# Expert stage of a routed FFN kernel: TensorE alternates by chunk between two slots' projections

**Trace summary.** The page is one execution under the profiler, slowest core; times in us unless marked ns, Lnnn a source line. Parts: engine busy times, 40 slices in busy tenths (PEclk is TensorE's granted clock), DMA queues, the critical chain, the costliest instruction groups (busy, mean ns, idle before and its releaser), DMA issues. The chain is left out here.

```text
span 209.8 us, 4134 instructions
## 1 busy us (share of the span) xinstructions
PE 159.1 (76%) x1210; PEld 116.7 (56%) x1210; DVE 134.7 (64%) x470; ACT 97.9 (47%) x158; POOL 123.7 (59%) x146
## 2 busy tenths in 40 slices
PE   7896976995978777755890006999999999999910
PEld 2453443564544444415260005999999999999900
DVE  3447799969989869896959616655555555543200
ACT  2269966684757676642830002444444444444300
POOL 3403334575685873778656803277777777777540
PEclk9999799588899969695555555899999999999995
DMA  5999400000010100010013123344421011111000
GB/s 152 308 354 306 120 3 0 12 26 13 13 44 13 39 25 25 13 41 25 25 50 93 59 68 84 81 112 98 122 67 42 27 42 40 32 40 55 15 0 0
DMA packets 15780, 14.07 MB, mean 67 GB/s; under 512 B 2172, under 2 KB 12679, under 8 KB 15760
## 3 DMA queue, kind: packets, MB, share of 16 engines
q1 hardware_dynamic: 13488, 9.60, 16.6%
q0 software_dynamic: 2272, 4.22, 6.4%
HBM read 9.07 MB, written 5.20 MB: 68 GB/s over the span
## 5 line engine op out<-in xcount | busy, mean ns | idle before, releaser
L263 POOL DMA_INDIRECT out_dram<-yo,xg x39 | 38.6, 989 | 12.2 <-issue 9.9
L236 POOL DMA_INDIRECT rows_by_expert<-row,place x32 | 37.8, 1180 | 10.9 <-issue 8.0
L329 ACT ACTIVATE hid<-gates 128x512 f32<-128x512 f32 x39 | 23.3, 598 | 40.1 <-PE gates L622 40.1
L634 PE MATMUL gates<-w,hid 128*128 x312 | 41.4, 277 | 0.0
L533 PE MATMUL T<-ones 128*128 128x512 bf16 x98 | 33.5, 494 | 7.6 <-DVE lg_x L381 6.5
L634 PEld LDWEIGHTS gates<-w,hid 128*128 128x128 f32 x312 | 37.9, 192 | 0.0
L620 PE MATMUL gates<-xh,w1h 128*128 128x128 bf16 x156 | 31.8, 228 | 0.7 <-DVE xl L518 0.6
L621 PE MATMUL gates<-xl,w1h 128*128 128x128 bf16 x156 | 31.4, 226 | 0.0
L622 PE MATMUL gates<-xh,w1l 128*128 128x128 bf16 x156 | 31.4, 226 | 0.0
L518 DVE TENSOR_TENSOR xl<-T,xh 128x128 bf16<-128x128 f32 x39 | 11.4, 291 | 29.4 <-ACT xh L333 29.2
L533 PEld LDWEIGHTS T<-ones 128*128 128x128 bf16 x98 | 11.1, 122 | 28.4 <-issue 13.4
(11 more groups left out here) (107 smaller groups left out, 300.9 us busy)
## 6 DMA issues: line engine op xcount, KB each, us to landing
xg<-rows_by_expert SPq DMA_DIRECT2D x39, 64.5 KB, 1.9
x<-in_L_attn_x_t_dram SPq DMA_DIRECT2D x8, 256.0 KB, 5.0
w<-in_L_ffn_w_dram SPq DMA_DIRECT2D x1, 2048.0 KB, 10.2
out_dram<-yo,xg POOLq DMA_INDIRECT x39, 2.3
rows_by_expert<-filler SPq DMA_DIRECT2D x8, 64.5 KB, 3.3
rows_by_expert<-row,place POOLq DMA_INDIRECT x32, 2.4
W_nat<-in_L_attn_W_dram SPq DMA_DIRECT2D x1, 192.0 KB, 2.8
gw_nat<-in_L_ffn_gate_w_dram SPq DMA_DIRECT2D x1, 4.0 KB
```

The lines of the kernel that those rows point to most:

```text
L236: pool.indirect_dma_start(rows, bass.IndirectOffsetOnAxis(place[:, b % 2, t:t + 1], 0), row[:, b * BT + t, :], None, bounds_check=last_row ...
L263: pool.indirect_dma_start(out_rows, bass.IndirectOffsetOnAxis(xg[n - 4][:, D:D + 1].bitcast(i32), 0), yo[r][:], None, bounds_check=last_to ...
L329: act.activation(hid[:, n % 3], PU[n % 3], ACT.Gelu).then_inc(s["gelu_done"], 1)
L634: ins = pe.matmul(PY[m % 3], hid[:, m % 3, c * P:(c + 1) * P], w2[:, bass.ds(w + c * D, D)], start=(c == 0), stop=(c == FC - 1))
```

**Starting point.**

| what | value |
|---|---|
| time, median of 3 runs | 212.14 us (210.71 to 212.94) |
| span of the profiled execution, first to last instruction (its own time is not given apart from it) | 209.8 us |
| TensorE matmul busy | 159.1 us (76%) |
| VectorE / ScalarE / GpSimd busy | 134.7 / 97.9 / 123.7 us |
| mean granted TensorE clock | 0.849 of full speed |
| first up projection of the expert stage starts | 128.41 us |
| last residual add (`yo`) of the expert stage starts | 199.90 us |

**Task.**

```python
def _L0_ffn_ref(x, gate_w, w1, w2):              # E = 8 experts, D = 128, F = 512
    tokens = x.reshape(-1, d)
    logits = tokens @ gate_w.T
    expert_ids = jnp.argmax(logits, axis=-1)
    dispatch = jax.nn.one_hot(expert_ids, n_experts, dtype=tokens.dtype)
    h = jnp.einsum('td,edf->etf', tokens, w1)     # up projection
    h = jax.nn.gelu(h, approximate=False)
    out_e = jnp.einsum('etf,efd->etd', h, w2)     # down projection
    out = jnp.einsum('etd,te->td', out_e, dispatch)
    return out.reshape(b, s, d)

x = x + _L0_attn_ref(_layernorm(x, axis=-1), L0_attn_W)
x = x + _L0_ffn_ref(_layernorm(x, axis=-1), L0_ffn_gate_w, L0_ffn_w1, L0_ffn_w2)
```

**Modification.** The transpose of slot n+2 moves to the front of step n, ahead of the up projection. Then one loop over the four chunks does, for each chunk, the three up products of slot n and the down matmul of slot n-2. The waits for `xl` of slot n and gelu of slot n-2 both stand ahead of the loop. `up_done` is raised after the up products of the last chunk and `down_done` after the last down matmul. No instruction is added or removed, and the other engines' programs are as they were.

```diff
             for n in FFN_STEPS:
-                if is_slot(n):
-                    w = first_channel[n]
+                if is_slot(m := n + 2):
+                    wait(pe, "norm2", m + 1)
+                    pe.transpose(PX[m % 2], xn2[:, m % 3], ident[:]).then_inc(s["xg_turned"], 1)
+                going_up, going_down, m = is_slot(n), is_slot(n - 2), n - 2
+                if going_up:
                     wait(pe, "xl_done", n + 1)
-                    for c in range(FC):
+                if going_down:
+                    wait(pe, "gelu_done", m + 1)
+                    if not going_up:
+                        wait(pe, "y_done", m - 2)
+                for c in range(FC):
+                    if going_up:
+                        w = first_channel[n]
                         o = PU[n % 3][:, c * P:(c + 1) * P]
                         hi, lo = w1h[:, bass.ds(w + c * P, P)], w1l[:, bass.ds(w + c * P, P)]
                         pe.matmul(o, hi, xh[:, n % 3], start=True, stop=False)
                         pe.matmul(o, hi, xl[:, n % 3], start=False, stop=False)
                         ins = pe.matmul(o, lo, xh[:, n % 3], start=False, stop=True)
-                    ins.then_inc(s["up_done"], 1)
-                if is_slot(m := n + 2):
-                    wait(pe, "norm2", m + 1)
-                    pe.transpose(PX[m % 2], xn2[:, m % 3], ident[:]).then_inc(s["xg_turned"], 1)
-                if is_slot(m := n - 2):
-                    w = first_channel[m]
-                    wait(pe, "gelu_done", m + 1)
-                    if not is_slot(n):
-
-                        wait(pe, "y_done", m - 2)
-                    for c in range(FC):
+                        if c == FC - 1:
+                            ins.then_inc(s["up_done"], 1)
+                    if going_down:
+                        w = first_channel[m]
                         ins = pe.matmul(PY[m % 3], hid[:, m % 3, c * P:(c + 1) * P], w2[:, bass.ds(w + c * D, D)],
                                         start=(c == 0), stop=(c == FC - 1))
-                    ins.then_inc(s["down_done"], 1)
+                        if c == FC - 1:
+                            ins.then_inc(s["down_done"], 1)
                 if is_slot(m := n + 1) and m % GROUP == 0:
                     _, found = nc.values_load_multi_w_load_instructions(
```

**After the run.** Run time went up by 4.9%.

The kernel became slower: 222.53 us (median, 221.69 to 223.44) against 212.43 us, a ratio of 1.0488 with a 95% interval of 1.0433 to 1.0543. The prediction was 215.0 us, so the direction was right and the size was missed by far. Ahead of the expert stage the granted clock differs between executions, and the ratios are those of the runs that it did not slow.

The account below looks back on a forecast made before the run. TensorE's stream was taken to set the pace. The mean step grows 0.06 to 0.10 us, 2.2 to 3.6 us in 36 steps, plus perhaps 0.4 us at the first slot: about 3 us more, 215.0 us, range 210.5 to 220.5.

Parts of the forecast that it names:

- The bare step: TensorE's step that waits for nothing: 0.79 us for up projection and transpose, 0.89 us for down matmuls, 1.68 us in all.
- a side sentence: Each f32 weight load might show behind a short bf16 product, four times a step: some 7 to 8 us more.
- The bubbles: TensorE's idle time after the 0.77 us register load: at most 2.2 us to win; 0.2 to 0.3 us of load shows.
- charged every step for the wait: Transpose at the step's head: the queue reaches it hardly ahead of its data, paying 0.05 to 0.15 us a step.
- The chain behind the transpose's wait: Gelu's start to next normalization's end on ScalarE and VectorE: 1.72 us, awaited by a transpose one 1.68 us step later.
- The way to a faster kernel: The normalization arrives in time and TensorE's bubbles vanish: 210.0 us; chance of faster by over 1% 0.14.

**Why the prediction was right in direction and wrong in size.**

**Main cause.** Alternating by chunk puts an f32 weight load behind a short bf16 product (128 columns) four times a step. Each such switch costs 0.055 us. The bare step, which waits for nothing, grows from 1.68 to 1.89 us, and that is 7.3 of the 10.3 us lost in the 35 steps where both pipelines are full. Measured alone, without waits or address arithmetic, a chunk of three bf16 products and one f32 matmul takes 0.444 us; in blocks of four it takes 0.405. Making the last bf16 product twice as long does not lengthen the chunk at all, so the lost time is one in which something runs beside the product ahead, as the weight load does. With alternation by two chunks the step was 1.77 us, and with alternation undone but the transpose still moved 1.72 to 1.73 us: the cost goes with the number of switches.

The rule that fits these times is that each product takes the longer of its own stream and the next one's weight load. In the changed kernel a load starts with the product ahead of it (164.48 behind 164.47). A bf16 product streams in 0.055 us and an f32 pass in 0.111. The f32 load is worked out at 0.11 us, from the 0.055 that a short product hides and the 0.055 that show. It is not read from the records. Four of them, from separate stretches of the changed kernel, are of the first pass of a down matmul, the second pass, an f32 weight load of a down pass, and the f32 weight load of a transpose:

```profile
155.90 0.33 PE L636 MATMUL gates<-w,hid 128*128 x1
...
163.81 0.28 PE L636 MATMUL gates<-w,hid 128*128 x1
...
166.58 0.19 PEld L636 LDWEIGHTS gates<-w,hid 128*128 128x128 f32 x1
...
167.69 0.14 PEld L616 LDWEIGHTS T<-ident,xn 128*128 128x128 f32 x1
```

The record of a first pass starts 0.055 us after the short product, before its load's record of 0.19 us ends. The lost time stands inside it: it lasts 0.33 us where a second pass lasts 0.28. So what holds the pass up is inferred from the runs and not seen. Nor does the type alone decide: a transpose has f32 weights too, with a load record of 0.14 us, and in the kernel before it followed a short product with nothing lost. Why is open.

The Trainium skill, page "TensorE: Matmul & The Clock Gate", section "LDWEIGHTS (loading the stationary operand)", gives the number of columns over 1.2 in ns, which for 128 columns is an estimate of 107 ns; the 0.11 us worked out here agree, though the record of 0.19 us is longer. The Trainium skill, same page, section "Weight-path perf modes — Fast Weight Load (FWL) and DoubleRow", says that the fast load is on for 128 weights of a type other than FP32, about twice as fast as measured there; bf16 products that follow each other every 0.055 us, each with a weight load, fit that.

**The step that failed.** The prediction took the bare step as unchanged, 1.68 us, and told of the weight loads in a side sentence that stayed out of the sum: 0.05 us four times a step, 7 to 8 us. That term was put at nothing without a stated reason, and measured 7.3 us: the step without waits was 1.89 us. With it the forecast would have been 222 to 223 us; 222.53 was measured. Durations of the kernel before were added up without asking what their neighbours hid. In that kernel a transpose stood between the up products and the down matmuls, it started 0.05 us after the last short product, and no load showed; the change took this neighbour away and made four switches a step.

**The bubbles, the time lost around register loads, were forecast well in size, and in part in cause.** The prediction had the transpose's wait at the head of the step, which keeps the queue from running ahead, and mixed chunks, so that the register load shows: 2.2 to 3.6 us more. Measured are 3.0 us more beyond the bare step. When the 0.77 us load begins, 0.43 us of work is left in TensorE's queue instead of 0.89. Alternating with the transpose put last, the load begins 1.26 us ahead of the end of its step's matmuls, and the mean step is 1.886 us, the bare step. So mixed chunks do not let the load show by themselves. Three steps, with one load, lose 0.33 us in the kernel before, 0.5 with the transpose moved and no alternation, 0.6 with both, and nothing with alternation and the transpose last. The prediction also charged every step for the wait; the shortest steps of 1.89 us show no such charge. The transpose last was tried with alternation only; what it would do for the old order is not known.

**The chain behind the transpose's wait held too.** From gelu's start to the end of the normalization that the transpose needs, the prediction counted 1.72 us. Timeline of the kernel after:

```profile
167.72 0.60 ACT L329 ACTIVATE hid<-gates 128x512 f32<-128x512 f32 x1 [1.78 <-PE gates L631]
...
169.13 0.34 DVE L505 TENSOR_SCALAR xn<-xg,mv,rstd 128x128 f32<-128x128 f32 x1
...
169.69 0.27 PE L616 MATMUL T<-ident,xn 128*128 128x128 f32 x1
```

Gelu to the end of the normalization is 1.75 us (167.72 to 169.47), and the transpose that uses it starts at 169.69, on time but with the queue 0.2 us ahead at most. Longer steps than 1.68 us gave the chain room; it limited how far the queue ran ahead, and did not stop TensorE.

**The way to a faster kernel**, that the bubbles vanish (210.0 us), did not come about: 6.8 us beyond the bare step were lost in 35 steps. The mechanism exists, as alternation with the transpose last has no bubbles. Its step of 1.886 us is still above the 1.789 us of the kernel before, bubbles included. The bubbles were worth 3.8 us in 35 steps (the prediction had 2.2, by counting 36 steps of 1.74 us where there are 35 of 1.79), and the switches cost 7.3.

**What to carry to other kernels.**

Where TensorE sets the pace, cost a new order of matmuls product by product, with the weight load that follows each one, and not by durations from the old order. Here a bf16 product of 128 columns left 0.055 us of an f32 matmul's start in the open each time. So keep f32 matmuls in blocks, or put a longer product ahead of each block, and count the switches. A register load of 0.77 us in TensorE's queue hid only behind work that was already issued, so a wait that is met just in time at the head of each step takes that cover away even where it stops nothing itself.

**What the runs showed of the hardware.**

Two things are worth knowing. The same matmuls in another order took 0.055 us more for each f32 matmul behind a short bf16 product, at a granted clock of 1.00 (the step without waits went from 1.68 to 1.89 us), and a longer product (256 columns for 128) ahead of it was free. And the alternating stream with the transpose last hid every 0.77 us register load (34 equal steps of 1.89 us), where blocks of products in the old order let 0.33 us show each time. In the kernel before, the four up chunks behind a load started 0.24 us apart (165.75, 165.99, 166.23 and 166.47) where 0.17 us is their pace elsewhere: with its lead used up, the queue issued up products more slowly than TensorE takes them.
